# One program for the layer over columns and the layers over tokens of a cross-attention stack

## What was changed

The two blocks become one, `layers`. Layer 0's 16 tiles are now tiles -16 to -1 of the same run of slots; their scores use the same 4 banks, their turned probabilities and projections the same 3 banks, their probabilities the same ring (`probs`, `probsT`), and their output the same bank `o_ps`. Layer 0's tensors lie in SBUF over tensors that are only used later, with waits where those are first written. The matmul that weighs values runs over four turned tiles together, as before. The row constants of layer 1 (`rows1`) are loaded among layer 0's stage loads. Item 0's norms are made in another order on VectorE, and the other norms of layer 0 are placed in other slots. All tables are replaced: `PLACED`, `SPLITS`, `LO_PACE`, `TURNED_BY_ACT`, `KEPT_BY_ACT`, `WEIGHED_AT`, `HI_BY_ACT`.

```diff
-def instance_layer(core):
+class Columns:
...
-        for w in range(2):
-            variance(0, w)
-        for w in range(2):
-            norm(0, w)
+            for w in range(2):
+                column_variance(0, w)
+                column_norm(0, w)
...
-    placed = [(t + TURN, ("t", t)) for t in range(TILES)] + [(at(e, s), job) for e, s, job in PLACED]
-    jobs = Jobs(sorted(placed, key=lambda placed: placed[0]), 3)
+    placed = [(t + TURN, ("t", t)) for t in range(-L0_TILES, TILES)] + [(at(e, s), job) for e, s, job in PLACED]
+    jobs = Jobs(sorted(placed, key=lambda placed: (placed[0], 1 if placed[1][0] == "t" else 0 if placed[1] in AHEAD else 2)), 3)
...
+            for name in order[2:4]:
+                stream.load(sp, name)
             sp.dma_start(rows[:, :], a["rows1"].partition_broadcast(P)).then_inc(rows_loaded, 16)
+            for name in order[4:8]:
+                stream.load(sp, name)
+
+            sp.wait_ge(mm_done, jobs.done(("Mm", -1, B - 1)))
             sp.dma_start(rows2.rearrange("p g d -> p (g d)"), a["rows2"].partition_broadcast(P)).then_inc(rows2_loaded, 16)
...
+            def column_scores(t):
+                b, q = column_tile(t)
+                made = [("Mn", -1, b), ("Mm", -1, b)]
+                at_least(pe, exp_done, nth(t - TOGETHER))
+                if q == 0:
+                    pe.wait_ge(hi_done, max(rounded.index(job) for job in made) + 1)
+                cols = slice(q * P, (q + 1) * P)
+                to, (n_hi, n_lo), (m_hi, m_lo) = sc[t % TOGETHER][:, :], (n[:, b % G, cols] for n in Mn), (m[:, b % G, :] for m in Mm)
+                pe.matmul(to, n_hi, m_hi, start=True, stop=False)
+                if q == 0:
+                    jobs.wait_kept(pe, mm_kept, [("Mm", -1, b)])
+                pe.matmul(to, n_hi, m_lo, start=False, stop=False)
+                if q == 0:
+                    jobs.wait_kept(pe, mm_kept, [("Mn", -1, b)])
+                pe.matmul(to, n_lo, m_hi, start=False, stop=True).then_inc(scored, 1)
...
+            def column_weigh(first):
+                b, _ = column_tile(first)
+                at_least(pe, o_kept, b)
+                jobs.wait_kept(pe, mm_kept, [("V", -1, b)])
+                jobs.wait_kept(pe, mm_kept, [("t", t) for t in range(first, first + TOGETHER)])
+                tiles = slice(first % TURNED, first % TURNED + TOGETHER)
+                for c in range(QT):
+                    last = pe.matmul(o_ps[:, :], VT[:, b % G, c, :], probsT[:, tiles, c * P:(c + 1) * P], start=(c == 0), stop=(c == QT - 1))
+                last.then_inc(weighed, 1)
...
-            for s in range(-1, SLOTS):
+            for s in range(-L0_TILES - 2, SLOTS):
                 for t in tile_at(s, 0):
-                    if t % TOGETHER == 0:
+                    if t < 0:
+                        column_scores(t)
+                    elif t % TOGETHER == 0:
                         scores(t)
...
         core = Core(nc, stack, a)
-        instance_layer(core)
-        r = stack.enter_context(nc.sbuf_tensor("r", [P, B, D], F32))
-        token_layers(core, r, out)
+        layers(core, out)
```

More of the change, by code:

```diff
@@ L104, in kept, with wait_made @@
         return self.at[job] // self.banks + 1
+    def wait_made(self, engine, mm_done, jobs):
+        engine.wait_ge(mm_done, max(self.done(job) for job in jobs))
     def wait_kept(self, engine, mm_kept, jobs):
@@ new lines, in __init__ @@
+        self.w_sb = sb("weights", [P, 4, P])
+        self.WnT, self.WmT, self.Wl, self.WoT = (self.w_sb[:, n, :] for n in range(4))
+        self.WolT, self.bol = sb("WolT", [P, P]), sb("bol", [P, 1])
+        self.VT, self.Mn, self.Mm, self.c_sb, self.xn = own
+        self.raw2, self.raw3 = raw
+        self.stats, self.mv = sb("stats", [P, 2, B, 6]), sb("mv", [P, 2, B, 2])
+        self.neg_mean, self.shift = sb("neg_mean", [P, 2, B]), sb("shift", [P, 2, B])
+        self.veps, self.rstd, self.carrier = sb("veps", [P, 2, B]), sb("rstd", [P, 2, B]), sb("carrier", [P, 4])
@@ new lines, in __init__ @@
+        self.w_loaded, self.x_loaded, self.c_loaded = sem("w_loaded"), [sem(f"x_loaded{b}") for b in range(B)], [sem(f"c_loaded{b}") for b in range(B)]
+        self.masks_loaded, self.masks_made, self.cleared, self.made, self.aux_ready = (
+            sem(n) for n in ("masks_loaded", "masks_made", "cleared", "made", "aux_ready"))
+        self.folded, self.fold_kept = sem("folded"), sem("fold_kept")
+        self.stats_done, self.aggregated, self.var_ready, self.rstd_ready, self.shift_ready = (
+            sem(n) for n in ("stats_done", "aggregated", "var_ready", "rstd_ready", "shift_ready"))
@@ L619, with sources @@
+        self.normed = [[sem(f"normed_{what}{b}") for what in "cx"] for b in range(B)]
+    def sources(self, w):
+        return ((self.c_sb, self.cn), (self.core.x, self.xn))[w]
+L0_TILES = B * DC
 SESSIONS = [(1 + n // GROUPS, n % GROUPS) for n in range(3 * GROUPS)]
@@ L680, with nth, together @@
+def nth(t):
+    return t + L0_TILES + 1
+def together(t):
+    return (t + L0_TILES) // TOGETHER + 1
 class Mlp:
@@ L784, in gpsimd, with layers @@
                     core.stream.make_lo(pool, (name, n), cut)
-def token_layers(core, r, out):
+def layers(core, out):
     nc, a, stream, identity = core.nc, core.a, core.stream, core.identity
+    QT = D // P
     EPS = {1: 1e-6, 2: 1e-5, 3: 1e-6}
@@ L804, in token_layers @@
             norms.setdefault(at(*slot), []).append((what, e))
+    shifts = [(b, w) for slot in L0_NORMS.values() for what, b, w in slot if what == "norm"]
     out_slot = {job[1] * G + job[2]: s for s, at_slot in jobs.slots.items() for job in at_slot if job[0] == "o"}
@@ L812, in token_layers @@
         xT, cT = core.xT, core.cT
+        with ExitStack() as columns:
+            own = lambda name, shape, dt=F32: columns.enter_context(nc.sbuf_tensor(f"l0_{name}", shape, dt))
+            VT = own("VT", [P, G, DC, P])
+            Mn = own("Mn_hi", [P, G, D], F32R), own("Mn_lo", [P, G, D], F32R)
+            Mm = own("Mm_hi", [P, G, D], F32R), own("Mm_lo", [P, G, D], F32R)
+            c_sb, xn = own("c_sb", [P, B, D]), own("xn", [P, B, D])
         with ExitStack() as attention:
@@ L817, in token_layers @@
             k_sb = [core.k0, own("k1", [P, 2048])]
-            v_sb = [own(f"v{k}", [P, 2048]) for k in range(2)]
+            v1 = own("v1", [P, 2048])
+            v_sb = [own("v0", [P, 2048]), v1]
             masked = own("masked", [P, RING, BANK])
@@ L956, in weight, with make_columns @@
                 return [chunks(t[:, :], DC) for t in core.weight(name)]
+            def make_columns(job):
+                w, _, b = job
+                to = mm[jobs.bank(job)]
+                if w == "V":
+                    pe.wait_ge(l0.c_loaded[b], 16)
+                    pe.wait_ge(l0.fold_kept, 2)
+                else:
+                    pe.wait_ge(l0.normed[b][1 if w == "Mn" else 0], 1)
+                at_least(pe, mm_kept[jobs.bank(job)], jobs.before(job))
+                if w == "V":
+                    for c in range(QT):
+                        last = pe.matmul(to[:, c * P:(c + 1) * P], c_sb[:, b, c * P:(c + 1) * P], l0.WolT[:, :], start=True, stop=True)
+                else:
+                    weight, src = (l0.WnT, xn) if w == "Mn" else (l0.WmT, cn)
+                    last = pe.matmul(to[:, :], weight, src[:, b, :], start=True, stop=True)
+                last.then_inc(mm_done, 1)
             def make(job):
@@ L1042, in turn_probs, with spin @@
                 last.then_inc(mm_done, 1)
+            def column_weigh(first):
[4 more added lines that the diff above has]
+                tiles = slice(first % TURNED, first % TURNED + TOGETHER)
+                for c in range(QT):
+                    last = pe.matmul(o_ps[:, :], VT[:, b % G, c, :], probsT[:, tiles, c * P:(c + 1) * P], start=(c == 0), stop=(c == QT - 1))
+                last.then_inc(weighed, 1)
+            def spin(count):
+                for _ in range(count):
+                    pe.matmul(sc[0][:, 0:P], identity[:, :], identity[:, :], start=True, stop=True)
             def weigh(first):
@@ L1077, in down_free @@
                 jobs.wait_kept(pe, mm_kept, jobs.names)
-                pe.wait_ge(o_kept, UNITS)
-            for s in range(-1, SLOTS):
+                pe.wait_ge(o_kept, B + UNITS)
+            pe.wait_ge(l0.made, 2)
+            spin(8)
+            pe.wait_ge(l0.w_loaded, 16)
+            pe.wait_ge(core.cols_loaded, 16)
+            pe.matmul(sc[2][:, 0:P], l0.Wl, l0.WoT, start=True, stop=True)
+            pe.matmul(sc[3][:, 0:1], l0.WoT, core.col("bl"), start=True, stop=True).then_inc(l0.folded, 1)
+            for s in range(-L0_TILES - 2, SLOTS):
+                if s == 2 - L0_TILES:
+                    pe.wait_ge(l0.fold_kept, 2)
                 for t in tile_at(s, 0):
-                    if t % TOGETHER == 0:
+                    if t < 0:
+                        column_scores(t)
```

(96 more changed lines are left out.)

485 lines of the change are left out of this document (138 added, 347 removed), and 51 rows, old and new, of tables (KEPT_BY_ACT, PLACED, SPLITS).

## The computation

```python
# layer 0: attention over the 512 columns, instance norms, no mask
Mn = conv1x1(Wn, bn, inorm(x)); Mm = conv1x1(Wm, bm, inorm(ctx))
A  = softmax(einsum('bct,bcs->bts', Mn, Mm))
x  = conv1x1(Wo, bo, einsum('bcs,bts->bct', conv1x1(Wl, bl, ctx), A)) + x
# layer 1: 32 heads of 16 over 8 key/value heads, additive mask, LayerNorm(out @ Wo + bo + x)
# layer 2: 16 heads of 32, keys and values from LayerNorm(ctx), x + tanh(gate) * out
# layer 3: 16 heads of 32; queries from x, keys and values from concat(ctx, x)
x3 = rmsnorm(attention @ out_w + out_b + x)
x  = gelu(x3 @ mlp_w1 + mlp_b1) @ mlp_w2 + mlp_b2 + x
```

## Baseline

| what | us |
|---|---|
| median of 3 runs | 426.74 (425.1 to 440.64) |
| the profiled execution | 423.62 |
| its span on the slowest core (core 6) | 421.5 |
| spans of the other cores | 415.8 to 419.7 |
| busy: TensorE (PE) | 388.3 (92%) |
| busy: VectorE (DVE) | 262.1 (62%) |
| busy: ScalarE (ACT) | 233.1 (55%) |
| busy: GpSimd (POOL) | 239.8 (57%) |
| share of the chain that ended last: PE | 56% |
| the same: DVE, issue, ACT, POOL, DMA | 8%, 7%, 5%, 4%, 3% |

### Its profile

How to read it: one execution, slowest core, us unless ns; L and a number is a source line. 1 busy time by engine, 2 the same in 40 slices (tenths; PEclk the granted TensorE clock), 3 DMA queues, 4 the chain that set the end, 5 groups by cost and what they waited for, 6 DMA issues and landing times.

```text
span 421.5 us, 9334 instructions; the slowest of 8 cores (415.8 to 421.5 us)
## 1 busy us (share of the span) xinstructions
PE 388.3 (92%) x3276; PEld 326.3 (77%) x3276; DVE 262.1 (62%) x1032; ACT 233.1 (55%) x771; POOL 239.8 (57%) x218
## 2 busy tenths in 40 slices
PE   5799999678998999998999999998898999999997
PEld 4366677567886798876899789986676998989985
DVE  2585772489797987867433756447756499491301
ACT  2498551878796887876426575549686252110100
POOL 3268772469894454998702366558875665751000
PEclk9999999869999999999999999999999999999999
DMA  7501213902151000253300011111301132320002
GB/s 209 172 1 52 100 51 113 225 2 91 35 191 40 2 2 2 71 205 117 136 2 2 2 51 51 52 51 51 102 27 51 51 101 100 101 100 2 0 2 100
DMA packets 9517, 29.64 MB, mean 70 GB/s; under 512 B 1152, under 2 KB 1280, under 8 KB 9472
## 3 DMA queue, kind: packets, MB, share of 16 engines
q1 hardware_dynamic: 9328, 29.04, 20.9%
q10 hardware_dynamic: 144, 0.02, 0.0%
HBM read 28.00 MB, written 1.05 MB: 69 GB/s over the span
## 4 chain that ended last, share of the span: by engine, by line
PE 56%; DVE 8%; issue 7%; ACT 5%; POOL 4%; DMA 3%; DVEq 0%; ACTq 0%; POOLq 0%
PE t_mm L72 12%; PE t_mm L74 12%; PE t_mm L73 12%; PE t_mm L1041 4%; ACT t_probs L1147 3%; PE t_sc L72 3%; PE t_sc L74 3%; PE t_sc L73 3%; PE t_sc L1031 2%; DVE t_masked L1224 2%; POOL t_probs L1352 2%; DMA t_rows<-in_rows 2%; PE t_o L1070 1%; PE t_mm L991 1%; PE t_o L74 1%
## 5 line engine op out<-in xcount | busy, mean ns | idle before, releaser
L1147 ACT ACTIVATE t_probs<-t_masked,t_neg_max 128x128 f32<-128x128 f32 (+1 forms) x256 | 106.2, 420 | 25.4 <-DVE t_neg_max L1224 25.2
L161 POOL TENSOR_TENSOR w_lo<-stage,w_hi 128x512 fp32r<-128x512 f32 (+1 forms) x75 | 100.9, 1365 | 31.9 <-DVE w_hi L154 25.0
L1352 POOL TENSOR_TENSOR t_probs<-t_probs,t_recip 128x512 f32<-128x512 f32 x80 | 85.0, 1067 | 59.5 <-DVE t_recip L1231 59.5
L1224 DVE CUSTOM_DVE_ANT_0 t_masked<-t_sc,mask 128x128 f32<-128x128 f32 (+1 forms) x256 | 67.3, 319 | 11.2 <-issue 10.5
L1041 PE MATMUL t_mm<-identity,t_probs 128*128 128x128 f32 x320 | 50.1, 284 | 13.3 <-POOL t_probs L1352 10.2
L1041 PEld LDWEIGHTS t_mm<-identity,t_probs 128*128 128x128 f32 x320 | 35.5, 142 | 24.8 <-POOL t_probs L1352 17.5
L1147 ACT ACTIVATION_READ_ACCUMULATOR t_probs<-t_masked,t_neg_max 128x1 f32 x256 | 49.0, 192 | 0.0
L72 PE MATMUL t_mm<-xT_hi,w_hi 128*128 128x256 f32 x144 | 42.1, 292 | 1.4 <-DVE xT_lo L1182 0.7
L74 PE MATMUL t_mm<-xT_hi,w_lo 128*128 128x256 f32 x144 | 40.7, 283 | 0.0
L73 PE MATMUL t_mm<-xT_lo,w_hi 128*128 128x256 f32 x144 | 40.7, 283 | 0.0
L154 DVE CAST w_hi<-stage 128x512 fp32r<-128x512 f32 (+1 forms) x41 | 29.2, 763 | 5.8 <-DMA stage<-in_weights 5.8
(11 more groups left out here) (208 smaller groups left out, 1026.0 us busy)
## 6 DMA issues: line engine op xcount, KB each, us to landing
stage<-in_weights SPq DMA_DIRECT2D x37, 512.0 KB, 3.3
stage<-in_ctxT SPq DMA_DIRECT2D x4, 512.0 KB, 3.6
l_c_sb<-in_ctx SPq DMA_DIRECT2D x4, 256.0 KB, 6.6
x_cur<-in_x SPq DMA_DIRECT2D x4, 256.0 KB, 6.9
r<-in_ctx SPq DMA_DIRECT2D x2, 512.0 KB, 9.1
out<-t_probsT SPq DMA_DIRECT2D x4, 256.0 KB, 2.0
t_rows<-in_rows SPq DMA_DIRECT2D x1, 896.0 KB, 7.8
t_rows<-in_rows SPq DMA_DIRECT2D x1, 768.0 KB, 4.6
```

The costliest lines, as they stand in the source:

```text
L161: pool.tensor_tensor(lo, source(self.stage(n)), as_f32(hi), ALU.subtract).then_inc(self.lo_done, 1)
L1147: last = act.activation(probs[:, t % RING, cols], masked[:, t % RING, cols], ACT.Exp, scale=-1.0, bias=neg_max[:, t % RING, n:n + 1], accu ...
L1224: last = dve.tensor_tensor_reduce(out=masked[:, t % RING, cols], in0=sc[t % TOGETHER][:, cols], in1=mask, scale=-1.0, scalar=-MASKED, op0= ...
L1352: pool.tensor_tensor(p, p, recip[:, t % RING, 0:H].unsqueeze(2).to_broadcast([P, H, BANK // H]), ALU.mult).then_inc(scaled, 1)
```

## A guess before measuring

The prediction took TensorE to bound the kernel, busy for 388.3 of 421.5 us. Its sum was 426.7 - 9 (border) - 1 (start), about 416.5 us, with a range of 409 to 423 us.

## On the chip

The kernel now needs 4.0% less time.

The changed kernel is faster. Four timed executions took 408.58, 409.19, 420.56 and 421.74 us (median 414.88), a fifth 426.53 us. Without them the ratio to the kernel before is 0.9604, with a 95% interval of 0.9554 to 0.9654: about 17 us less than some 425 us.

A forecast was written before the change was run, and what follows sets the result against it.

The forecast's parts named there:

- The border: Between the two blocks, 70 to 110 us: TensorE 9.1 us empty, 4.1 us lost to clock; one program wins back 9 us.
- The other engines: From 80 to 110 us VectorE and ScalarE are busy about 24.4 of 30 us each, so not all 13.2 us return.
- The load: At the border the chain passes through a 7.76 us load of layer 1's row constants; issuing it early removes this.
- bad case: Through layers 0 and 1, shared banks and new tables make TensorE wait for copies: 425 us or a little more.
- The start: First scores need only high halves and two norms are reordered: 1 us of 1.7 + 1.6 us of waits.
- The tables: New tables of later sessions: counted as zero, give or take 3 us.

## Review

### Why the prediction was right in direction and too small in size

There is not one main cause. The kernel went from about 425 to 408.9 us by four steps of nearly one size: an earlier load of layer 1's row constants (4.2 us), new tables for layers 1 to 3 (3.9 us), one program with a new order within layer 0 (3.7 us), and the rest of layer 0's work run beside the start of session 0 (4.4 us). Over the median cores instead of the slowest ones the steps are 2.2, 4.6, 4.4 and 4.2 us. The forecast was 416.5 us, 10 us less: 9 us at the border, 1 us at the start, nothing for the tables. The direction was right, and its range of 409 to 423 us ends where the measured 408.6 and 409.2 us lie. Of the 6.2 us by which these steps go beyond the forecast, 3.9 us are the tables, which it put at zero; the rest, 2.3 us, is what the other three steps bring beyond its 10 us.

**The border, 9 us: near in size, by a mechanism that was told in part.** The prediction saw 9.1 us of idle TensorE and 4.1 us of lost clock from 70 to 110 us and took 9 of 13.2 us. The early load and the overlap, to which it pointed, brought 4.2 + 4.4 = 8.6 us by the slowest cores, 6.4 us by the median ones. Session 0's first exponentials come 9.5 us earlier, but 3.0 us of that are won within layer 0 and by leaving out the switch. What makes the hole is a change of limit. Up to there TensorE is full and ScalarE hardly works (2.77 us from 60 to 70 us); then ScalarE is nearly full and TensorE waits for the softmax chain (VectorE's maximum, ScalarE's exponential, GpSimd's scaling of the probabilities). With the one program kept, but all of layer 0 done first, the hole came back (TensorE busy for 1.66 us from 75 to 80 us, ScalarE for all 5) and the kernel took 413.3 us instead of 408.9 us. The switch of blocks itself costs TensorE little. On core 0 of the kernel before the last matmul of the first block starts at 69.78 us, and the scores that come next on TensorE show this wait ahead of them (start us, length us):

```profile
69.78 0.28 PE L74 MATMUL l_mm<-xT_hi,w_lo 128*128 128x256 f32 x1
70.88 1.17 PE L1031 MATMUL t_sc<-k,q 32*128 32x128 f32 x32 [0.82 <-PEq L283]
```

In one program the same two rows of core 0 are:

```profile
60.19 0.28 PE L74 MATMUL t_mm<-xT_hi,w_lo 128*128 128x256 f32 x1
61.08 1.17 PE L810 MATMUL t_sc<-k,q 32*128 32x128 f32 x32 [0.61 <-issue]
```

0.82 us against 0.61 us; with layer 0 first in the one program there is no wait in this place. So leaving out the switch saves TensorE 0.2 to 0.8 us. What it does to the other engines was not separated from the new order within layer 0: the two together are the 3.7 us. What moved is the work around it. Up to the first scores TensorE runs 280 matmuls before, and 252 after, on every core; on core 0 it is busy for 61.25 us of the first 72 us before, and for 54.6 us of the first 63 us after. So some 6 to 7 us of layer 0's work now run behind the first scores. The Trainium skill, "Perfetto Trace Analysis", section "Optimization Strategy", says that a kernel whose most-contended engine changes over time may gain "by interleaving those regimes"; the traces agree, with 4.4 us for the interleaving alone.

**The other engines: right, and the reason why session 0 got no shorter.** The prediction took 9 of the 13.2 us that it saw because VectorE and ScalarE are busy for 24.4 of 30 us behind the border. Session 0 takes 43.9 us after and 43.6 us before, though the early load helps it: ScalarE is busy for 40.48 us of the 44 us from 63 to 107 us on core 0. The gain is the earlier start, not a quicker stage.

**The load: in the right place, its own price too low.** The prediction named the 7.76 us load in the chain as what the way over the border runs through, and in its bad case gave the early load alone 1 to 2 us (425 us). The load moved ahead alone took the two blocks to 420.9 us, with the hole at the border as wide as before. The gain is smaller on the middle core than on the slowest one (in the executions timed, 2.2 us and 3.9 us: core medians of 419.4 and 417.2 us on average, slowest cores of 422.6 and 418.7 us). VectorE's waits show why: on the slowest core of the kernel before it waited 1.9 us for the load and 2.2 us ahead of statistics whose data is queued behind it, on core 2 for neither, and session 0 took 46.4 us on that slowest core against 42.4 to 44.2 us on the others. In the one program the load issued late cost 5.7 us; four loads queued behind it came late too, and VectorE stood 5.3 us ahead of work that TensorE waited for.

**The start, 1 us: the number is right, its reason is not.** Layer 0's first exponential comes 1.0 us earlier (16.5 to 15.5 us). The prediction took this from 1.7 + 1.6 = 3.3 us of waits, but on the slowest core after the waits in this place are 1.5 + 1.0 + 0.8 + 0.2 = 3.5 us. High halves are enough for the first score matmul, which starts at 11.21 us on core 0 instead of 14.20 us; the third one, on which the exponential depends, still needs a low half and starts at 13.87 instead of 14.75 us. That the size fits is luck. Layer 0 as a whole gained more: with layer 0 done first in the one program, session 0 starts at 69.8 us instead of 72.8 us. Only 1 of those 3 us was in a term.

**The tables, zero give or take 3 us: the step that failed.** The prediction said that TensorE has nearly no gaps before and after the border, and counted the late tables as zero. But TensorE is empty for 421.5 - 388.3 = 33.2 us, and only 9.1 us of that lie from 70 to 110 us. On the slowest core of the kernel before 8.5 us lie from 160 to 340 us, in the later sessions:

```profile
160.00:340.00 180.00, 171.54 (x1667) 147.28 (x1666) 112.63 (x475) 109.98 (x365) 115.51 (x103) 1.00 0.17 60
```

Most of it is waits for probabilities that GpSimd has not yet normalised. On core 0 of the kernel before they are, from 160 to 338 us:

```profile
PE t_mm L1041 <- POOL t_probs L1352: 6.1, 10, 1.2
```

After, from 153 to 322 us, they are 3.4 us in 6 waits, and the way from session 4 to the GELU takes 100.9 us instead of 108.7 us (some of that is work moved ahead). As one set the new tables of layers 1 to 3 took the two blocks from 420.9 to 417.05 us: for the same 1623 matmuls TensorE is empty for 4.7 us instead of 8.5 us. In parts they give less: from the middle of session 2 on they gave the two blocks 0.7 us, and the old ones there cost the one program 8.4 us. With only who does the work set back there, places kept new, it was 415.64 us, so most of the loss comes with the owners, that is with which engine makes a half or keeps a result, and at what pace. Whether new owners with old places would keep the gain, and how much hangs on the lead with which GpSimd adds a bias to the residual (3 slots before, 2 after), which stayed with the earlier tables in both cuts, was not tried, nor was any single entry.

### What to carry to other kernels

Where one stage fills TensorE and the next fills another engine, start the second one's chain before the first one's last TensorE work: look for a window in which TensorE is full and ScalarE empty, right ahead of one that is the other way round. A load that stands in the chain of waits is not worth its length there: look at what its consumer waited for it, at what the consumers of the loads queued behind it waited, and at the slowest core, not a middle one. A forecast of zero for a new table of slots needs TensorE's idle time under the old one summed first, and half of a table told little about the whole here.

### What was not expected of the hardware

The same load has different prices by what follows it in its queue. With the 896 KB of row constants issued at about 61 us beside session 0's start, its own consumer waited 2.0 us, the consumer of loads behind it 5.3 us, of which 2.0 us are there with an early load too.

After the change TensorE loses clock earlier in the start than before. On core 0 of the kernel after:

```profile
12.00:14.00 2.00, 0.63 (x2) 0.32 (x2) 1.92 (x9) 1.85 (x4) 0.59 (x2) 0.96 0.96 333
14.00:16.00 2.00, 2.00 (x5) 1.63 (x6) 1.44 (x7) 0.72 (x2) 0.55 (x1) 0.50 1.02 228
16.00:18.00 2.00, 2.00 (x6) 1.25 (x6) 1.48 (x4) 1.10 (x5) 1.04 (x1) 0.69 0.33 125
```

From 8 to 14 us TensorE is busy for 1.01 + 0.93 + 0.63 us of 6; then the clock is 0.50, and the 512-column score matmuls start 0.43 us apart (14.46, 14.89, 15.32 us). On core 0 before, the clock from 14 to 16 us is 1.00 and they start 0.23 us apart; this core loses clock later:

```profile
14.00:16.00 2.00, 1.80 (x8) 1.53 (x9) 1.89 (x10) 0.10 (x1) 0.55 (x1) 1.00 0.76 261
18.00:20.00 2.00, 1.20 (x2) 0.68 (x3) 1.38 (x7) 2.00 (x5) 1.59 (x3) 0.72 0.00 0
20.00:22.00 2.00, 2.00 (x5) 0.80 (x3) 0.39 (x1) 0.80 (x3) 0.73 (x1) 0.50 0.00 0
```

From 14 to 22 us the clock of core 0 is 0.80 in both kernels. Core 2 before had 0.50 from 14 to 16 us, and core 5 after kept 1.00 from 14 to 18 us, where the other seven had 0.57 to 0.68: it varies from core to core. 0.50 is 1.2 of the two levels 1.2 and 2.4 GHz, which the Trainium skill, "TensorE: Matmul & The Clock Gate", names as the idle and the busy rate in the section "What's actually happening"; the trace agrees. In such windows TensorE looks full at half its rate (2.00 of 2 us busy), so a busy share means little without the clock beside it.
